# Graph network and mixture of experts on one core: node blocks of 4, 7, 7 and 7 tiles, and a two-deep tail

### Which function is being tuned?

```python
xn = layernorm(x)                                   # x: 3125 x 256, fp32
# graph part: 53125 weighted edges, sorted by dst
agg = segment_sum(edge_weight[:, None] * xn[src], dst, 3125)
h = relu(((1 + eps) * xn + agg) @ w1 + b1)
# mix: linear attention, out = q (k^T v) / n, folded into one 256 x 256 matrix
x = x + (h @ w2 + b2) + (mix(xn) @ Wfc.T + bfc)
# feed-forward: top 2 of 8 experts, hidden size 512
u = layernorm(layernorm(x)) * gamma + beta
w = softmax(top2(u @ Wr + br))
x = x + sum over the two experts e of w_e * (gelu(u @ W1[e] + b1[e]) @ W2[e] + b2[e])
```

### What was edited?

The blocks become 4, 7, 7, 7. All 25 mix rows are put into three rounds instead of five, and the ring turns five deep at round 10. The number of expert tiles stays 78 slots (15, 21, 21, 21 for 19, 21, 21, 17), of which unused ones are skipped; 47 slots still stand among the rounds, and 31 behind them, now 10 kept ones and 21 of the last chunk for 14 and 17 before. `LAST` keeps 5 and 8 tiles of the first two chunks instead of 6 and 6. In the tail, from its second tile on, the transposes run two tiles ahead and use banks 6 and 7 (those of the edge rounds) in turn, and the second layer's sums alternate between banks 3 and 0. Loads of places run six tiles ahead instead of four.

```diff
-BLOCKS = (6, 7, 7, 5)
+BLOCKS = (4, 7, 7, 7)
...
-RA = 12
+RA = 10
...
-LAST = [min(6, low * 5 // 8) if c < NCH - 2 else 1 for c, low in enumerate(MIN_TILES)]
+LAST = [min(9, low * 5 // 8) if c < NCH - 2 else 1 for c, low in enumerate(MIN_TILES)]
...
-        GA, WA = 4, 3
+        GA, WA = 6, 3
...
                 if c == NCH - 2:
-                    now = min(now, 5 * turns // 2)
+                    now = turns if turns < 5 else len(left) - 10
...
+        TAIL_TILES = [item[1] for item in TAIL if item[0] == "tile"]
+        DEEP_FROM = TAIL_TILES[1]
+
+        def turn_bank(k):
+            return bank[6 + k % 2] if k > DEEP_FROM else bank[0]
+
+        def sum_bank(k):
+            return bank[0] if k > DEEP_FROM + 1 and k % 2 else bank[3]
+
+        def turns_in(k):
+
+            last = T0[chunk_of(k) + 1]
+            if k < DEEP_FROM:
+                ahead = [k + 1]
+            else:
+                ahead = [k + 1, k + 2] if k == DEEP_FROM else [k + 2]
+            return [n for n in ahead if n < last]
+
+        def head_turns(c):
+            return [T0[c], T0[c] + 1] if T0[c] > DEEP_FROM else [T0[c]]
...
             def u_transposes(k, used=True):
-                wait_from(pe, xfTe_ready, k)
+                wait_from(pe, xfTe_ready, k if not used or k <= DEEP_FROM else max(k - 1, DEEP_FROM + 1))
...
-                    ins = pe.transpose(bank[0][:, c * P:(c + 1) * P], ue[:, k % UE, c * P:(c + 1) * P], ident[:])
+                    ins = pe.transpose(turn_bank(k)[:, c * P:(c + 1) * P], ue[:, k % UE, c * P:(c + 1) * P], ident[:])
...
             def second_layer(k, used=True):
                 pe.wait_ge(h_ready, k + 1)
-                wait_from(pe, ye_ready, k)
+                wait_from(pe, ye_ready, k - 1 if used and k > DEEP_FROM + 2 else k)
...
             def tile(k, always=False):
...
+                if k == DEEP_FROM:
+                    pe.wait_ge(group_added, NG)
                 if always or is_sure(k):
                     first_layer(k)
-                    if not final:
-                        u_transposes(k + 1)
+                    for n in turns_in(k):
+                        u_transposes(n)
```

More of the change, by code:

```diff
@@ L1173, in evac_xfT @@
                 for c in range(KC):
-                    ins = dve.tensor_scalar(xfTe[:, k % 2, c, :], bank[0][:, c * P:(c + 1) * P], gammaT[:, c:c + 1],
+                    ins = dve.tensor_scalar(xfTe[:, k % 2, c, :], turn_bank(k)[:, c * P:(c + 1) * P], gammaT[:, c:c + 1],
                                             betaT[:, c:c + 1], ALU.mult, ALU.add)
@@ L1182, in evac_y @@
                 dve.wait_ge(ye_psum, k + 1)
-                dve.tensor_tensor(ye[:, k % 2, :], bank[3][:, 0:D], b2e[:, bass.ds(e, 1), :].rearrange("p a d -> p (a d)"),
+                dve.tensor_tensor(ye[:, k % 2, :], sum_bank(k)[:, 0:D], b2e[:, bass.ds(e, 1), :].rearrange("p a d -> p (a d)"),
                                   ALU.add).then_inc(ye_ready, 1)
             def head(c):
-                evac_xfT(T0[c])
+                for n in head_turns(c):
+                    evac_xfT(n)
             def tile(k, always=False):
                 c = chunk_of(k)
-                if k + 1 < T0[c + 1]:
-                    evac_xfT(k + 1)
+                for n in turns_in(k):
+                    evac_xfT(n)
                 if k > T0[c]:
@@ L1492, in second_layer @@
                 for m in range(HC):
-                    ins = pe.matmul(bank[3][:, 0:D], hT[:, k % 2, m, :], w2e[:, bass.ds(e, 1), m, :].rearrange("p a d -> p (a d)"),
+                    ins = pe.matmul(sum_bank(k)[:, 0:D], hT[:, k % 2, m, :], w2e[:, bass.ds(e, 1), m, :].rearrange("p a d -> p (a d)"),
                                     start=(m == 0), stop=(m == HC - 1))
@@ L1507, in head @@
                 pe.wait_ge(mixed_ready, NT)
-                u_transposes(T0[c])
+                for n in head_turns(c):
+                    u_transposes(n)
             def tile(k, always=False):
                 first, final = k == T0[chunk_of(k)], k + 1 == T0[chunk_of(k) + 1]
+                if k == DEEP_FROM:
+                    pe.wait_ge(group_added, NG)
                 if always or is_sure(k):
                     first_layer(k)
-                    if not final:
-                        u_transposes(k + 1)
+                    for n in turns_in(k):
+                        u_transposes(n)
                     if not first:
@@ L1533, in tile @@
                     first_layer(k, used=False)
-                    u_transposes(k + 1, used=is_sure(k + 1))
+                    for n in turns_in(k):
+                        u_transposes(n, used=is_sure(n))
                     if not first:
```

### Where does the old version spend its time?

How to read it: one execution, slowest core, us unless ns; L and a number is a source line. 1 busy time by engine, 2 the same in 40 slices (tenths; PEclk the granted TensorE clock), 3 DMA queues, 4 the chain that set the end, 5 groups by cost and what they waited for, 6 DMA issues and landing times.

```text
span 824.9 us, 12592 instructions
## 1 busy us (share of the span) xinstructions
PE 589.1 (71%) x3330; PEld 458.0 (56%) x3330; DVE 351.5 (43%) x1249; ACT 169.2 (21%) x463; POOL 505.9 (61%) x557
## 2 busy tenths in 40 slices
PE   1946859748731469889765987798849887679970
PEld 0834427525510358557554864576628786569950
DVE  4675345333441234536622444365412244626322
ACT  1341100001100112233110322232202244213220
POOL 2156777777777777777777777777773730523004
PEclk9967969878675699997896998997979998869995
DMA  8699366333333776764348865843367742678713
GB/s 223 195 343 386 108 201 214 106 105 105 106 103 102 258 224 195 216 205 138 112 118 270 261 204 162 288 139 110 107 207 240 236 149 90 174 227 277 247 65 101
DMA packets 91957, 150.94 MB, mean 183 GB/s; under 512 B 18163, under 2 KB 57129, under 8 KB 91746
## 3 DMA queue, kind: packets, MB, share of 16 engines
q0 software_dynamic: 28768, 67.57, 27.6%
q1 hardware_dynamic: 51346, 71.52, 27.1%
q10 hardware_dynamic: 11760, 10.87, 4.1%
HBM read 116.60 MB, written 33.25 MB: 182 GB/s over the span
## 4 chain that ended last, share of the span: by engine, by line
POOL 46%; PE 25%; issue 17%; DMA 5%; DVE 4%; ACT 1%; ACTq 1%; SPq 0%; POOLq 0%; DVEq 0%; PEldq 0%
POOL ring L708 22%; POOL xnT L708 18%; PE bank L1481 8%; PE bank L1493 7%; POOL place_rows L735 6%; PE bank L1245 2%; PE bank L1349 2%; DMA ring<-in_edge_weight 2%; PE bank L1389 1%; PE bank L1397 1%; PE bank L1469 1%; DMA ring<-xn_rows,srct 1%; ACT hT L874 1%; DMA y_rows<-ye 1%; DMA shared<-in_W 1%
## 5 line engine op out<-in xcount | busy, mean ns | idle before, releaser
L708 POOL DMA_INDIRECT ring<-xn_rows,srct x224 | 212.2, 947 | 107.5 <-issue 67.0
L708 POOL DMA_INDIRECT xnT<-xn_rows,srct x192 | 181.9, 948 | 58.5 <-issue 58.2
L993 DVE TENSOR_SCALAR onehot<-iotaP,rel,wt 128x64 f32<-128x64 f32 x416 | 99.1, 336 | 164.4 <-PE bank L1349 164.2
L1481 PE MATMUL bank<-xfTe,shared 128*128 128x128 f32 x1056 | 140.5, 290 | 14.6 <-DVE xfTe L1174 8.1
L1481 PEld LDWEIGHTS bank<-xfTe,shared 128*128 128x128 f32 x1056 | 136.0, 205 | 20.2 <-DVE xfTe L1174 11.0
L1493 PE MATMUL bank<-w2e,hT 128*128 x528 | 134.5, 400 | 15.9 <-ACT hT L874 6.9
L874 ACT ACTIVATE hT<-bank,b1T 128x128 f32<-128x128 f32 x312 | 89.2, 368 | 194.0 <-PE bank L1481 186.9
L1349 PE MATMUL bank<-ring,onehot 128*64 128x256 f32 x448 | 73.1, 483 | 67.7 <-DMA ring<-xn_rows,srct 52.2
L1493 PEld LDWEIGHTS bank<-w2e,hT 128*128 128x128 f32 x528 | 100.1, 200 | 32.1 <-issue 19.7
L1174 DVE TENSOR_SCALAR xfTe<-bank,gammaT,betaT 128x128 f32<-128x128 f32 x156 | 56.8, 405 | 107.1 <-PE bank L1469 105.5
L1349 PEld LDWEIGHTS bank<-ring,onehot 128*64 128x64 f32 x448 | 38.5, 170 | 94.8 <-DMA ring<-xn_rows,srct 57.5
(11 more groups left out here) (163 smaller groups left out, 522.9 us busy)
## 6 DMA issues: line engine op xcount, KB each, us to landing
shared<-in_W SPq DMA_DIRECT2D x66, 512.0 KB
ue<-place_rows SPq DMA_DIRECT2D x78, 128.0 KB, 4.0
y_rows<-ye ACTq DMA_DIRECT2D x78, 128.0 KB
place_rows<-zeros SPq DMA_DIRECT2D x2, 2688.0 KB, 23.1
w2e<-in_W SPq DMA_DIRECT2D x1, 4096.0 KB, 17.9
ring<-xn_rows,srct POOLq DMA_INDIRECT x224
xnT<-xn_rows,srct POOLq DMA_INDIRECT x192
out<-xres SPq DMA_DIRECT2D x25, 112.0 KB
```

What stands on the lines that cost most here:

```text
L708: pool.indirect_dma_start(out=msg_at(r * RT + j), out_offset=None, in_=xn_rows, in_offset=bass.IndirectOffsetOnAxis(ap=at(j), axis=0)).the ...
L993: ins = dve.tensor_scalar(onehot[:, k % 2 * RT + j, :], iotaP[0:LANES, 0:W], rel_flat[:, bass.ds(t + j, 1)], wt[:, bass.ds(t + j, 1)], ALU ...
L1481: ins = pe.matmul(bank[1 + k % 2][:, m * P:(m + 1) * P], w1s[:, k % S4, c, m * P:(m + 1) * P], xfTe[:, k % 2, c, :], start=(c == 0), stop= ...
```

### What were the times without the change?

| Engine or group | busy | share or mean |
|---|---|---|
| TensorE matmuls | 589.1 us | 71% |
| GpSimd | 505.9 us | 61% |
| VectorE | 351.5 us | 43% |
| ScalarE | 169.2 us | 21% |
| edge gathers, L708 (224 + 192) | 394.1 us | 947 ns |
| scatters to places, L735 (50) | 59.3 us | 1186 ns |
| return gathers, L751 (26 + 24) | 47.4 us | 947 ns |

### What was predicted before the run?

GpSimd was taken to bound the kernel until its last gather at 624 us, then TensorE. Terms of -15 + 5 - 2 + 15 + 5 = +8 us, less about 9, gave -1 us: 823 us, 811 to 833 in 8 of 10 cases.

### Did it help?

Run time went up by 1.8%.

The changed kernel takes 838.1 us (median of four runs, 835.18 to 839.25), beside 824.17 us for the kernel before; the ratio is 1.0178, 95% interval 1.0143 to 1.0213. The profiled execution took 839.24 us, with a span of 837.5 us.

A forecast was written before the change was run, and what follows sets the result against it.

The forecast's parts named there:

- The bounds: Whole kernel: GpSimd's gathers and scatters bound it until the last gather at 624 us, TensorE after it.
- The last gather 6 us earlier: Edge rounds: new blocks remove the scatters of two node tiles, four issues of 1.48 us, before the last gather: 6 us.
- The suspect named for such a delay, nine mix rows a round: Early rounds: nine mix rows a round delay the two-deep gather ring; part of the way to 835 us.
- The tail 15 us earlier: After the last gather: last round follows by about 5 us, two tiles behind it; tail starts some 15 us earlier.
- Routing 5 us longer: Last chunk, grown from five node tiles to seven: its routing gets 5 us longer, by estimate.
- First scatter to first tile 2 us shorter: Last chunk: fourteen scatters and 12.5 us of loads make 33 us, instead of 35.5: 2 us less.
- Four more return gathers, 5 us: End of the last chunk: four more return gathers cost 5 us.
- Four more tiles, 15 us: Last chunk's expert tiles: four more tiles cost 15 us.
- About 9 us back from transposes two tiles ahead and a second sum bank: Tail: removes short waits around routing and in the last, partly empty tiles, about 9 us; nothing from the saturated stretch.
- The strongest other way: TensorE at half clock after idling, little from pipelining, two-deep ring delayed: 835 us; slower by over 1% had chance 0.18.
- 12.5 was reckoned: Last chunk, between scatters and first tile: 12.5 us of loads, beside fourteen scatters at 1.48 us.

### Why was the prediction wrong?

The forecast was 823 us, no real difference; measured were 838.1 us. Two terms of the forecast's sum failed: 9 us that transposes two tiles ahead and a second sum bank were to give back, of which the runs show about 2 to 5; and a tail starting 15 us earlier, which started 9.4 us earlier. **The main cause is the size of the last block.** The nodes of the last block can be routed only after the last edge round, so everything that it needs lies in the open at the end. Going from five to seven node tiles there lengthened routing from 48.2 to 54.9 us, the last chunk's expert tiles from 71.8 to 83.3 and the way back from 18.1 to 24.1, together 24.1 us, against 11.5 us won ahead of them (9.4 at the start of the tail, 2.1 between scatters and first tile). With the blocks alone put back to 6, 7, 7, 5 (and 14 kept tiles) the kernel took 823.98 us, a ratio of 1.0013 (0.9984 to 1.0042) to the kernel before. No run moved the first or the last block alone. What the smaller first block costs, a wait of GpSimd of 6.57 us at 159 us, lies ahead of the last edge gather, and there the changed kernel was still 2.2 us ahead.

Step by step:

- *The bounds.* That GpSimd's gathers set the pace until the last one, and TensorE the last chunk's tiles, fits: moving one round so that GpSimd no longer waited brought the last gather forward by 5.0 us and the end of the profiled span by 2.7, and in 740 to 780 us TensorE is busy for 39.08 of 40 us.
- *The last gather 6 us earlier* (four scatters fewer): the mechanism was right, the size off, 2.2 us. By its seventeenth gather GpSimd was 3.0 us ahead (62.53 instead of 65.51 us), which the forecast had not counted, but it lost 6.57 us at 159 us. The suspect named for such a delay, nine mix rows a round, did not do it: their 36 matmuls take 8.5 us and the whole round 10.5, beside the 10 us in which GpSimd issues a round, and GpSimd waited 0.59 us there. Round 9 had come to stand behind the first chunk's `z` while the ring was still two rounds deep. With that round moved ahead of it and the mix rows left as they were, the wait vanished and the kernel took 832.71 us, 1.0115 of the kernel before instead of 1.0178.
- *The tail 15 us earlier*: 9.4 us. Most of the rest is the step above; besides, TensorE had waited 3.48 us for the last round's rows, and the round then took 3.47 us instead of 1.95, at a granted clock of 0.53.
- *Routing 5 us longer*: 6.6 us. *First scatter to first tile 2 us shorter*: 2.1 us, right. *Four more return gathers, 5 us*: 6.0 us.
- *Four more tiles, 15 us*: 11.5 us. The records show 18 first layers in the last chunk for 15 (288 and 240 matmuls, 16 each), so three more tiles were in use, at 3.8 us each; the four slots were counted as four used tiles.
- *About 9 us back from transposes two tiles ahead and a second sum bank*: this step failed, and it carried the sum from +8 to -1. No row had priced it. The routing and the tiles measured above already hold all that it gave back, so beside them the 9 us are missing whole. With the 5.6 us that the tail's start fell short they make up the miss: the profiled span grew by 12.6 us, 13.6 more than the forecast -1, and the errors of the other terms (+1.6, -0.1, +1.0 and -3.5 us) nearly cancel. With the tail put back to one tile ahead the kernel took 840.63 us (1.0235, 1.0198 to 1.0272, beside 1.0178 for the change), and its trace shows routing 0.9 us and the tiles 1.1 us longer. Two tiles ahead removed the 0.90 us waits for the transposed tile. But the longer waits at the last, partly unused tiles were for something else: 0.87 and 2.20 us for the evacuated sum `ye`, 2.24 us for the gelu `hT`, and the last one stands with the same 2.24 us in the kernel with one tile ahead. With the blocks put back and this tail left in, the kernel was no faster than before the change.
- *The strongest other way* in the forecast named 835 us, with half clock after the idle stretch, little from the pipelining and a delay at the two-deep ring. All three were there, though the ring's delay had another source, and the half clock cost little, as follows. That 835 lies so close to the measured time is in part luck.

The idle stretch itself, 14 us behind the fourteen scatters, was not the loss. The half clock behind it cost some 2.6 us (an estimate: first layers of 3.76 and 2.72 us instead of 1.95 each). With fourteen tiles kept instead of ten, TensorE worked 28.61 us instead of 17.04 in 700 to 740 us, and the ratio was 1.0176 (1.0127 to 1.0225) for 1.0178. The chain of waits of the changed kernel shows why, from the last scatter to the first tile:

```profile
716.19 3.79 DMA place_rows<-shared,backi
720.44 0.43 SPq L633
721.87 0.43 SPq L633
722.34 0.44 SPq L633
722.82 0.47 SPq L636
724.12 5.86 DMA shared<-in_W
730.11 3.76 PE bank L1503 x16
```

The data lands, the sync engine (SPq) issues the six loads of rows and then the first load of weights, and those weights land 5.86 us later: 13.9 us from the last scatter's start to the first tile (12.5 was reckoned), and no work of TensorE is in it. The Trainium skill, Perfetto Trace Analysis, section "DMA Instruction — SWDGE (GPSIMD)", says that the recorded end of such an instruction is the end of writing descriptors and not of moving the data. The trace agrees: the scatter at 716.19 us is recorded with 1.18 us, and its data landed 3.79 us after its start.

What stays open is the exact worth of the two-ahead tail: 2 us by the two traces, about 5 by the ratios, which leave anything from about 1 to 9. Open, too, is what each block would cost alone.

### What carries over to other kernels?

Where a stage can start only when a producer has ended, size the last piece by what it leaves exposed, and add up all that hangs on it: routing, scatters, tiles and the way back. Work dealt out ahead of that point is free only as long as the producer waits for nothing, and filling an idle engine gains nothing if a chain of other engines and transfers sets the next start. A saving from deeper pipelining is to be priced by the rows that name the awaited tile; idle time for another operand stays.

### What did the runs show of the hardware?

TensorE's granted clock was 0.50 in 722 to 734 us, behind 14 us without work, 0.72 in 734 to 737 us and 1.00 in 740 to 780 us, where TensorE worked almost without a pause. So the first tile after the wait ran at the lower of the two levels, 1.2 instead of 2.4 GHz: its first layer took 3.76 us and the second tile's 2.72, instead of 1.95. The Trainium skill, TensorE: Matmul & The Clock Gate, Part 1, states that the throttled level is the default and that activity releases it; the trace agrees. Not expected was how little this is worth here: where kept tiles filled the stretch, the clock stood at 0.80 in 700 to 740 us instead of 0.68, and the first layer of the last chunk's first tile still took 3.51 us.
